# x1 of groups 3 to 7 turned by transposing DMA transfers instead of on TensorE

## The diff under test

x1 of groups 3 to 7 is split into its float16 parts by VectorE before it is turned (`split_x1_flat`), both parts side by side in 128 x 1024 float16 for each pair of tiles, and a transposing transfer from ScalarE's queue writes them turned into `x1T`. The buffers for the parts before the turning lie in `w0` and `srow`. TensorE's `turn_x1` is not called in these groups. Group 3 joins the groups that VectorE makes by two tiles at a time, and its first two layer-1 products come ahead of the last two rows of its aggregation. The chunks behind which ScalarE issues the transfers or casts are new.

```diff
@@ -34,11 +34,13 @@
 
 TURNED = 2
 
-PAIRED = (1, 2)
-
-
-SPLIT_BEHIND = {0: (8, 11, 8, 13), 1: (5, 8, 9, 12), 2: (6, 9, 10, 13), 3: (11, 14, 11, 15), 4: (13, 15, 13, 15),
-                5: (15, 15, 15, 15), 6: (15, 15, 15, 15)}
+PAIRED = (1, 2, 3)
+
+BY_DMA = 3
+
+
+SPLIT_BEHIND = {0: (8, 11, 8, 13), 1: (5, 8, 9, 12), 2: (6, 9, 10, 13), 3: (7, 13, 12, 15), 4: (10, 15, 10, 15),
+                5: (10, 15, 10, 15), 6: (12, 15, 12, 15)}
 
 FINAL_ORDER = [GROUPS - 1, 0] + list(range(GROUPS - 2, 0, -1))
 RSQRT_SEED = float(0x5F1FFFF9)
@@ -78,8 +80,9 @@
         x0T = sb("x0T", [P, GD], F32)
         selfs = sb("selfs", [P, GD], F32)
         spare = sb("spare", [P, GD], F32)
-        x1T_hi = [sb("x1T_hi%d" % p, [P, 2 * D], F16) for p in range(2)]
-        x1T_lo = [sb("x1T_lo%d" % p, [P, 2 * D], F16) for p in range(2)]
+        x1T = [sb("x1T%d" % p, [P, 4 * D], F16) for p in range(2)]
+        x1T_hi = [x1T[p][:, 0:2 * D] for p in range(2)]
+        x1T_lo = [x1T[p][:, 2 * D:4 * D] for p in range(2)]
 
 
         x_turned = {g: quarter(3 if g < EARLY else 4, g - (TURNED if g < EARLY else EARLY)) for g in range(TURNED, GROUPS)}
@@ -117,6 +120,9 @@
         rstd2 = [sb("rstd2_%d" % b, [P, TPG], F32) for b in range(2)]
         shift = [sb("shift%d" % b, [P, TPG], F32) for b in range(2)]
 
+
+        x1r = [w0[:, :].bitcast(F16), srow[:, :].bitcast(F16)]
+
         raw = part32[:, (GROUPS - 1) * ROW32:]
         raw_at = [0]
 
@@ -150,12 +156,13 @@
             turned xT_taken l0_ready l0_taken wprod_ready wprod_taken wmax_ready wsum_ready wscale_steps
             wscale_ready wparts_ready bcs_ready bias_steps biasb_ready mask_ready s_ready srow_ready comb_ready
             comb_taken ssum_ready scol_ready dmax_ready rdeg_ready nb_scale_ready pre_ready u_ready st_ready mv_ready
-            inv_steps rstd_ready x1_ready tp_ready x1hi_ready x1lo_ready l1_ready yhi_ready ylo_ready l1_taken
+            inv_steps rstd_ready x1_ready tp_ready x1hi_ready x1lo_ready x1r_hi x1r_ready l1_ready yhi_ready ylo_ready l1_taken
             row_ready row0_ready own_ready own_moved fin_ready v_ready z_ready st2_ready mv2_ready
             rstd2_ready shift_ready act_out out_ready out_done""".split()
         S = {n: sem(n) for n in names}
         adj_in = [sem("adj%d" % k) for k in range(SLOTS + MORE)]
         xT_got = {g: sem("xT_got%d" % g) for g in range(TURNED, GROUPS)}
+        x1T_in = [sem("x1T_in%d" % p) for p in range(2)]
         x_got = [sem("x_got%d" % g) for g in range(GROUPS)]
 
         def slot_of(n):
@@ -234,7 +241,16 @@
 
             def x1_high(g, p):
                 act.wait_ge(S["tp_ready"], 2 * g + p + 1)
-                nc.scalar.copy(x1T_hi[p][:, :], TP_BANK[g][p][:, :]).then_inc(S["x1hi_ready"], 1)
+                nc.scalar.copy(x1T_hi[p], TP_BANK[g][p][:, :]).then_inc(S["x1hi_ready"], 1)
+
+            def x1_over(g, p):
+                if g < BY_DMA:
+                    x1_high(g, p)
+                    return
+
+                act.wait_ge(S["x1r_ready"], 2 * (g - BY_DMA) + p + 1)
+                act.dma_start_transpose(x1T[p][:, :].rearrange("p (c i) -> p c i", i=P), x1r[p]
+                                        ).then_inc(x1T_in[p], 16)
 
             def y_high(g, tiles):
                 for k in tiles:
@@ -263,17 +279,17 @@
                     if g >= 1:
                         pair0, first, pair1, last = SPLIT_BEHIND[g - 1]
                         if c == pair0:
-                            x1_high(g - 1, 0)
+                            x1_over(g - 1, 0)
                         if c == pair1 and g - 1 not in PAIRED:
-                            x1_high(g - 1, 1)
+                            x1_over(g - 1, 1)
                         if c == first:
                             y_high(g - 1, (0, 1))
                         if c == pair1 and g - 1 in PAIRED:
-                            x1_high(g - 1, 1)
+                            x1_over(g - 1, 1)
                         if c == last:
                             y_high(g - 1, (2, 3))
-            x1_high(GROUPS - 1, 0)
-            x1_high(GROUPS - 1, 1)
+            x1_over(GROUPS - 1, 0)
+            x1_over(GROUPS - 1, 1)
             y_high(GROUPS - 1, range(TPG))
             for n, g in enumerate(FINAL_ORDER[:-1]):
                 act.wait_ge(S["shift_ready"], n + 1)
@@ -427,8 +443,17 @@
 
             def split_x1(g, p):
                 dve.wait_ge(S["x1hi_ready"], 2 * g + p + 1)
-                nc.vector.tensor_tensor(x1T_lo[p][:, :], TP_BANK[g][p][:, :], x1T_hi[p][:, :], ALU.subtract
+                nc.vector.tensor_tensor(x1T_lo[p], TP_BANK[g][p][:, :], x1T_hi[p], ALU.subtract
                                         ).then_inc(S["x1lo_ready"], 1)
+
+            def split_x1_flat(g, p):
+                n = 2 * (g - BY_DMA) + p + 1
+                tiles = x1[g][:, 2 * p * D:2 * (p + 1) * D]
+                dve.wait_ge(S["x1_ready"], g * TPG + 2 * p + 2)
+                nc.vector.tensor_copy(x1r[p][:, 0:2 * D], tiles).then_inc(S["x1r_hi"], 1)
+                dve.wait_ge(S["x1r_hi"], n)
+                nc.vector.tensor_tensor(x1r[p][:, 2 * D:4 * D], tiles, x1r[p][:, 0:2 * D], ALU.subtract
+                                        ).then_inc(S["x1r_ready"], 1)
 
             def take_l1(g, tiles):
                 for k in tiles:
@@ -531,11 +556,17 @@
                     normed(g, FIRST)
                     if g == 2:
                         close_row(1, LAST)
+                    if g >= BY_DMA:
+                        split_x1_flat(g, 0)
                     residual(g, LAST)
-                    split_x1(g, 0)
+                    if g < BY_DMA:
+                        split_x1(g, 0)
                     normed(g, LAST)
+                    if g >= BY_DMA:
+                        split_x1_flat(g, 1)
                     take_l1(g, FIRST)
-                    split_x1(g, 1)
+                    if g < BY_DMA:
+                        split_x1(g, 1)
                     take_l1(g, LAST)
                     neighbour_scale(g)
                 else:
@@ -544,8 +575,12 @@
                     if g == 0:
                         take_l0(5, 0)
                         take_l0(5, 1)
-                    split_x1(g, 0)
-                    split_x1(g, 1)
+                    if g >= BY_DMA:
+                        split_x1_flat(g, 0)
+                        split_x1_flat(g, 1)
+                    else:
+                        split_x1(g, 0)
+                        split_x1(g, 1)
                     if g == 0:
                         take_l0(6, 0)
                         take_l0(6, 1)
@@ -765,7 +800,13 @@
 
             def layer1_products(g, k):
                 t, p = g * TPG + k, k // 2
-                pe.wait_ge(S["x1lo_ready"], 2 * g + p + 1)
+                if g < BY_DMA:
+                    pe.wait_ge(S["x1lo_ready"], 2 * g + p + 1)
+                else:
+                    pe.wait_ge(x1T_in[p], 16 * (g - BY_DMA + 1))
+                    if k == 0:
+
+                        pe.wait_ge(S["l1_taken"], t)
                 if t == 0:
                     pe.wait_ge(S["wparts_ready"], 4)
 
@@ -880,10 +921,11 @@
 
                 pe.wait_ge(S["own_ready"], TPG * (g - 1))
                 row_until(g, 0, lower - 2)
-                turn_x1(g, 0)
-                turn_x1(g, 1)
+                if g == 3:
+                    layer1_products(g, 0)
+                    layer1_products(g, 1)
                 row_until(g, lower - 2, lower)
-                for k in range(TPG):
+                for k in range(2 if g == 3 else 0, TPG):
                     layer1_products(g, k)
                 diagonal(g)
             row_0(GROUPS - 1, range(TPG))
```

## The program it belongs to

```
s   = adj @ x[:, 0]                       # only the first column of x
x1  = layernorm(x + relu(x @ w_self.T + s[:, None] * sum(w_neigh, axis=1)))
deg = sum(adj > 0, axis=1)
agg = (adj > 0) @ x1 / maximum(deg, 1)
out = concat([x1 @ W_self + b_self, agg @ W_nb + b_nb]) @ W_comb + b_comb
return layernorm(x1 + relu(out))
```

## Baseline

| | |
|---|---|
| time, median of 3 runs | 359.16 us (357.37 to 360.45) |
| time of the profiled execution | 358.87 us |
| its span | 357.1 us |
| TensorE busy | 338.2 us, 95% |
| VectorE busy | 204.8 us, 57% |
| ScalarE busy | 166.5 us, 47% |
| share of TensorE in the chain that ended last | 76% |
| share of DMA in that chain | 11% |

### One profiled run, no edit

One profiled execution on the slowest core, in us unless ns is written; L12 is line 12 of the kernel. 1 busy time (PEld: TensorE's weight loads), 2 busy tenths in 40 slices (PEclk: granted clock), 3 DMA queues, 4 the chain that ended last, 5 costly groups with the idle time before them and its releaser, 6 DMA issues.

```text
span 357.1 us, 6891 instructions
## 1 busy us (share of the span) xinstructions
PE 338.2 (95%) x2775; PEld 266.9 (75%) x2775; DVE 204.8 (57%) x775; ACT 166.5 (47%) x205; POOL 13.8 (4%) x26
## 2 busy tenths in 40 slices
PE   7777899989999999999999999999999999999993
PEld 4565576747757967867896789678877888888882
DVE  3325597984967557436705740575026999461965
ACT  1343889888789686575574554200011224220200
POOL 8000000000000000000000300000000000000000
PEclk9999999999999999999999999999999999999999
DMA  7999999999999969996984993000000112200110
GB/s 269 412 371 412 407 404 406 408 407 409 407 397 386 412 237 351 342 338 216 337 322 153 317 321 131 1 2 2 2 0 3 59 61 88 91 31 29 41 50 30
DMA packets 23856, 80.89 MB, mean 227 GB/s; under 512 B 2720, under 2 KB 3376, under 8 KB 23824
## 3 DMA queue, kind: packets, MB, share of 16 engines
q1 hardware_dynamic: 21456, 72.16, 53.4%
q0 software_dynamic: 2368, 8.28, 6.3%
HBM read 76.24 MB, written 4.19 MB: 225 GB/s over the span
## 4 chain that ended last, share of the span: by engine, by line
PE 76%; DMA 11%; DVE 10%; issue 1%; ACT 1%; SPq 0%; DVEq 0%
PE work L730 38%; DMA arena<-adjT_dram 11%; PE acc L730 10%; PE L L779 9%; PE L L730 6%; PE S L714 3%; PE T L779 3%; PE S L730 2%; PE T L730 2%; DVE mask L395 1%; DVE yhl L390 1%; PE T L723 1%; DVE stats L408 1%; ACT mask L232 1%; PE T L762 1%
## 5 line engine op out<-in xcount | busy, mean ns | idle before, releaser
L730 PE MATMUL work<-yhl,mask 128*128 128x256 f16 x1312 | 147.2, 273 | 0.1
L730 PEld LDWEIGHTS work<-yhl,mask 128*128 128x128 fp8e4 x1312 | 128.1, 98 | 17.0 <-DVE mask L451 0.4
L232 ACT ACTIVATE mask<-arena 128x1024 fp8e4<-128x1024 int32 x95 | 98.9, 1055 | 49.9 <-DMA arena<-adjT_dram 49.6
L730 PE MATMUL acc<-yhl,mask 128*128 128x256 f16 x384 | 44.6, 273 | 0.0
L730 PEld LDWEIGHTS acc<-yhl,mask 128*128 128x128 fp8e4 x384 | 37.0, 98 | 6.9 <-issue 2.5
L232 ACT ACTIVATE mask<-mask 128x1024 fp8e4<-128x1024 int32 x33 | 34.6, 1056 | 10.1 <-DMA mask<-adjT_dram 9.9
L430 DVE TENSOR_TENSOR x1T_lo<-T,x1T_hi 128x512 f16<-128x512 f32 x8 | 5.5, 691 | 55.2 <-ACT x1T_hi L237 55.2
L282 ACT ACTIVATE mask<-mask,shift,rstd 128x256 f32<-128x256 f32 x20 | 10.4, 589 | 32.6 <-DVE shift L614 32.6
L714 PE MATMUL S<-mask,xs 128*32 128x512 fp8e4 x256 | 18.9, 382 | 5.9 <-ACT mask L232 5.9
L437 DVE SCALAR_TENSOR_TENSOR yhl<-L,yhl 128x256 f16<-128x256 f32 x24 | 10.2, 423 | 22.1 <-ACT yhl L243 22.1
L237 ACT CAST x1T_hi<-T 128x512 f16<-128x512 f32 x8 | 4.6, 576 | 37.3 <-PE T L762 37.3
(11 more groups left out here) (146 smaller groups left out, 360.5 us busy)
## 6 DMA issues: line engine op xcount, KB each, us to landing
arena<-adjT_dram SPq DMA_DIRECT2D x95, 512.0 KB, 7.4
mask<-adjT_dram SPq DMA_DIRECT2D x33, 512.0 KB, 7.9
mask<-xtile_dram POOLq DMA_DIRECT2D x7, 512.0 KB, 7.6
mask<-xT_dram POOLq DMA_DIRECT2D x6, 512.0 KB, 20.5
out_dram<-mask SPq DMA_DIRECT2D x10, 256.0 KB, 2.0
mask<-xtile_dram SPq DMA_DIRECT2D x1, 512.0 KB, 3.4
mask<-wc_dram POOLq DMA_DIRECT2D x1, 512.0 KB, 14.6
out_dram<-spare SPq DMA_DIRECT2D x2, 256.0 KB, 2.3
```

What stands on the lines that cost most here:

```text
L232: nc.scalar.activation(mask8[:, o:o + CT * IW], stage[slot_of(n)], ACT.Sign, saturate=False).then_inc(S["mask_ready"], 1)
L730: last = mm(dst, mask8[:, o:o + P], yhl[:, (2 * j + part) * D:(2 * j + part + 1) * D], start=(clear and part == 0), stop=(stop and part == ...
```

## Timing with the edit

The kernel now needs 3.6% more time.

The changed kernel takes 371.84 us (median of 4 runs, 370.28 to 373.90) against 359.14 us (median of 4 runs): 1.0365 times the time before, 95% interval 1.0324 to 1.0406. It is slower by 12.7 us. The profiled execution is the longest of the four, 373.90 us; its span is 372.1 us, 15.0 more than before.

The account below looks back on a forecast made before the run. From group 3 on TensorE was taken to bound the kernel; 4.4 us of turning saved, less a wait of some 2 us in group 3, gave 2.4 us and 356.7 us, 8 times in 10 between 354.0 and 363.0.

Parts of the forecast that it names:

- slower by over 1%: Whole kernel: the case that the change makes it slower by over 1%, given a chance of 0.24.
- The step that failed: the transfer at about 4.5 us: Turning of x1 by DMA: a transposing transfer of 256 KB was put at about 4.5 us.
- The place of the wait: Group 3: TensorE waits some 2 us for x1, nearly all of it for pair two.
- TensorE was ready 4.3 us behind the first pair's issue: Group 3: pair one split at about 120 us, wanted by TensorE at 124.3, leaving its transfer 4.3 us.
- Groups 4 to 7 without a wait: Groups 4 to 7: x1 is ready many us before it is needed, so no wait, or little, was counted.
- Taking the turning off TensorE: TensorE, groups 3 to 7: ten turnings of 0.44 us for each pair of tiles go, 4.4 us in all.
- The times at which VectorE had the pairs ready: Group 3 on VectorE: pair one is split at about 120 us and pair two at about 126.
- The strongest way to the other side: Transposing transfers take 8 us or more beside the loads; groups 3 and 4 wait some 9 us, time about 364 us.

## Afterwards

### Why the prediction was wrong

It said 356.7 us, in a range of 354.0 to 363.0, and gave slower by over 1% a chance of 0.24. The kernel took 371.84 us.

**The cause.** The main cause of the 12.7 us is that the transposing transfers of 256 KB, issued while adjacency loads were in flight, landed late, in 9.4 to 14.7 us in groups 3 to 5 where quiet ones took 3.1 to 4.0, and that TensorE waited for them: 10.4 us in group 3, 5.4 us in group 4. With group 3 alone turned by DMA the kernel took 369.1 us. With the same transfers as plain copies it took 360.33 us. With the loads held back while they ran, transposing transfers landed in 3.1 to 3.5 us, in a kernel with only group 3 by DMA and in one with groups 4 to 7, and TensorE's wait for the turned x1 went from 8.9 us to 0.6 in the one and from 3.0 us to none in the other. Loads beside a transposing transfer don't always cost so much: with group 3 left on TensorE, those of groups 4 to 6 landed in 5.9 to 7.2 us, much as plain copies did (6.3 to 6.6).

**The step that failed: the transfer at about 4.5 us.** The prediction put the transposing transfer between 256 KB out on quiet queues (2.0 us) and 512 KB in beside the loads (7.6 us). It took 14.7 and 9.4 us in group 3. Of the 14.7 a quiet transfer is 3.5; a plain copy at the same place took 7.2, so 3.7 us more are what this stretch cost a transfer of either kind; the last 7.5 us came with the transposition, in 1056 small packets where the copy has 144. Neither of the two transfers that it went by was a transposing one, and interpolating between plain ones gives no bound for one. The place of the wait was wrong as well. The prediction had 2 us, nearly all for the second pair; TensorE was ready 4.3 us behind the first pair's issue, as forecast, so 14.7 less 4.3 is the wait of 10.4 us, all of it for the first pair, and the second pair was there when it was wanted.

**Groups 4 to 7 without a wait.** The prediction had x1 ready many us before it is needed in these groups. This step failed in group 4: its first pair was split 7.0 us ahead of its use and its transfer issued 6.1 us ahead, which is no slack for a landing of 11.5 us and left a wait of 5.4 us. Groups 5 to 7 were right but for 0.4 us in group 5.

**The clock, left out.** The prediction had no term for products at a lower clock. TensorE's granted clock fell to 0.50, its lower level (1.2 of 2.4 GHz), while it waited for these transfers, and the 12 products behind each of the two long waits took 2.1 and 2.0 us more. So the waits of 10.4 and 5.4 us cost a fifth and over a third more than themselves. The wait of 3.0 us in the kernel with group 3 left on TensorE cost 1.9 us more in the same way; behind the waits of 2.9 and 1.8 us of the kernel with plain copies the granted clock was 1.00.

**What was right.** Taking the turning off TensorE removes 0.87 us a group where the transfer is in time. Where group 3 stayed on TensorE, the loads were held during the transfers and ScalarE's casts came ahead of the held conversions, four groups by DMA made the kernel 1.5 us faster (0.9957 times), after 2.2 us of new waits for masks. The times at which VectorE had the pairs ready were close: forecast about 120 and 126 us, found 118.7 and 124.9. The strongest way to the other side that the prediction named, landings of 8 us and more beside the loads, is what happened in groups 3 to 5, but it named 9 us of waits and 364 us; the waits were 16.2 us with 4.1 us of slow products on top.

**Transposing against plain, by group.** The Trainium skill, Advanced Engine Details and Errata, section X-Bar Transpose (TRN2), states that transposing DMAs on this chip are as fast as regular ones, at an expected 350 to 400 GB/s. For quiet queues the landings agree (3.1 to 4.0 us, and 3.6 to 4.0 for a plain copy of the same bytes). Beside loads they agree in part: 5.2 to 7.2 us against 6.3 to 6.6 in group 6 and, with group 3 on TensorE, in groups 4 to 6; but in groups 3 to 5 of the changed kernel 9.4 to 14.7 us against 3.4 to 7.2, and there the measurement decides against the sentence. As to the rate, a quiet transposing transfer moved 277 GB/s at most, in a window of 1 us; transfers of 256 KB are too short to show what a long one reaches.

### What to carry to other kernels

Price a transfer by a row of the same kind in the same traffic; a transposing one among bulk loads took up to four times its quiet time here. Put it where the bulk loads are over (group 7 here; in group 6, where they ran out, it had ample time) or give it over 15 us from its issue to its use. Count from the issue and not from when the data is ready: an engine that issues in program order can be late with it, as ScalarE was by 2.7 us in one of these kernels. Holding loads back for it works on its landing, but in a kernel whose engines run in program order every cast behind a held conversion is held as well.

### What the runs showed of the hardware

Two kinds of traffic on the same 16 DMA engines slowed each other. DMA queues (packets, MB, share of 16 engines' time; q1 the loads, q10 the turned x1) in the 16 us of group 3's transfers in the kernel after (118.5 to 134.5 us), in the same 16 us of the kernel before, then in the 4.9 us of group 4's transfers (147.8 to 152.7 us) in the first kernel that held the loads for groups 4 to 6:

```profile
q1 hardware_dynamic: 853, 3.12, 66.2%
q10 hardware_dynamic: 2112, 0.52, 46.4%
```

```profile
q1 hardware_dynamic: 1370, 4.99, 82.5%
```

```profile
q10 hardware_dynamic: 2112, 0.52, 56.1%
```

Both queues together moved 3.64 MB where the loads alone had moved 4.99. A transposing packet was under way for 0.464 x 16 x 16 us / 2112 = 56 ns beside the loads, and for 0.561 x 16 x 4.9 us / 2112 = 21 ns alone (30 ns by the same sum in group 7 of the kernel after). A load packet was under way for 0.662 x 16 x 16 us / 853 = 199 ns, against 0.825 x 16 x 16 us / 1370 = 154 ns before. These are not times that a packet had an engine to itself, as packets overlap.

The transfer also began late. In the 3 us from group 3's first issue only the loads' queue moved packets in the kernel after (118.7 to 121.7 us, first line); with group 3 alone by DMA and the loads held, the whole transfer went in its first 3 us (119.4 to 122.4 us, second line):

```profile
q1 hardware_dynamic: 327, 1.20, 100.6%
```

```profile
q10 hardware_dynamic: 1056, 0.26, 45.6%
```

The plain copy at this place moved no packet in its first 3 us either, so this is no matter of transposing; it has a large part in the 3.7 us by which that copy was slower than a quiet transfer. The delay is not fixed: group 4's transfer in the kernel with group 3 on TensorE began to move 1.3 us from its issue.

The Trainium skill, DMA: Bandwidth & Descriptors, section Queues, rings and completion order, says that an engine alternates between its queues packet by packet. Alternation alone doesn't make these rows. One load packet of 3.7 KB and one of 248 bytes in turn, at 148 ns (the loads in the first 3 us) and 21 to 30 ns, would move some 350 to 370 GB/s on 16 engines, by an estimate from these rows, and measured were 66 to 114. Why stays open, and so does why the same transfer of group 4 took 11.5 us in one kernel and 7.2 in another, and how far a single execution's traffic decides it. No run separates the turning from the small size of its packets.

The issue of a transposing transfer beside loads held ScalarE's queue 1.25 to 3.9 us, longest for the second of two in a row; with the loads held the second took 1.3 to 1.4 us, and a plain copy's issue 0.5 to 0.6 us. No wait of TensorE was traced back to it.
